# Three expert groups per attention step, VectorE for the emptying arithmetic, and expert-row loads split over two queues

**Trace summary.** How to read it: one execution, slowest core, us unless ns; L and a number is a source line. 1 busy time by engine, 2 the same in 40 slices (tenths; PEclk the granted TensorE clock), 3 DMA queues, 4 the chain that set the end, 5 groups by cost and what they waited for, 6 DMA issues and landing times.

```text
span 982.6 us, 23202 instructions
## 1 busy us (share of the span) xinstructions
PE 710.9 (72%) x6142; PEld 479.0 (49%) x6142; DVE 662.3 (67%) x1976; ACT 576.8 (59%) x1313; POOL 547.9 (56%) x895
## 2 busy tenths in 40 slices
PE   3279889888798888988888888888887765314510
PEld 1145555555465555655555565555554564214500
DVE  5288889888787778777788878878886333511113
ACT  1237778777577777777776777767665542202300
POOL 7122256566555555555766666576666476671055
PEclk8569999999899999999999999999999896656755
DMA  2635555555456666666776766667564365625732
GB/s 69 177 81 136 142 131 133 131 149 151 116 155 169 179 162 172 159 168 164 186 197 156 180 162 174 160 172 185 156 164 131 112 182 161 188 67 163 208 95 78
DMA packets 189568, 147.98 MB, mean 151 GB/s; under 512 B 20612, under 2 KB 173924, under 8 KB 189444
## 3 DMA queue, kind: packets, MB, share of 16 engines
q1 hardware_dynamic: 128516, 102.11, 40.6%
q10 hardware_dynamic: 52736, 27.59, 9.8%
q0 software_dynamic: 8192, 16.79, 6.4%
HBM read 84.91 MB, written 60.95 MB: 148 GB/s over the span
## 4 chain that ended last, share of the span: by engine, by line
PE 41%; DVE 15%; issue 13%; SPq 10%; DMA 7%; ACT 6%; POOL 3%; another core or an unknown queue 2%; ACTq 1%; DVEq 0%; POOLq 0%
PE mx_ps L1644 9%; PE st_ps L1679 8%; PE o_ps L1693 6%; DVE negmax L1271 6%; SPq L564 5%; PE st_ps L1785 4%; PE misc L1625 3%; DMA k_aug<-k_d 2%; POOL yg L812 2%; ACT pr L996 2%; PE misc L1702 2%; PE st_ps L1771 2%; DMA k_d<-parts 1%; PE misc L1719 1%
## 5 line engine op out<-in xcount | busy, mean ns | idle before, releaser
L1271 DVE TENSOR_REDUCE negmax<-mx_ps 128x2 f32<-128x512 f32 x512 | 340.9, 686 | 80.8 <-PE mx_ps L1644 56.1
L996 ACT ACTIVATE pr<-st_ps 128x512 f32<-128x512 f32 x512 | 289.9, 597 | 62.2 <-PE st_ps L1679 46.9
L1644 PE MATMUL mx_ps<-k_aug,q_aug 126*128 126x256 bf16 x1024 | 202.0, 281 | 56.8 <-DVE negmax L1271 33.2
L1679 PE MATMUL st_ps<-q_aug,k_aug 128*128 128x256 bf16 x1024 | 180.5, 279 | 12.7 <-ACT xsT L1032 9.2
L812 POOL DMA_INDIRECT yg<-ys_d,gidx x128 | 125.3, 979 | 87.1 <-DMA ys_d<-ys_sb 40.1
L797 POOL DMA_INDIRECT xs_d<-h,slot x128 | 129.4, 1011 | 65.2 <-DVE slot L1374 33.5
L1693 PE MATMUL o_ps<-pr,v_aug 128*32 128x256 f32 x2048 | 138.6, 388 | 30.5 <-issue 30.3
L1644 PEld LDWEIGHTS mx_ps<-k_aug,q_aug 126*128 126x128 bf16 x1024 | 79.6, 98 | 151.4 <-issue 144.5
L1679 PEld LDWEIGHTS st_ps<-q_aug,k_aug 128*128 128x128 bf16 x1024 | 99.2, 102 | 47.0 <-issue 31.5
L1693 PEld LDWEIGHTS o_ps<-pr,v_aug 128*32 128x32 f32 x2048 | 55.7, 109 | 79.7 <-issue 59.1
L1771 PE MATMUL st_ps<-ident,xs_sb 128*128 128x128 f32 x288 | 50.6, 308 | 60.0 <-DMA xs_sb<-xs_d 53.8
(11 more groups left out here) (156 smaller groups left out, 1211.9 us busy)
## 6 DMA issues: line engine op xcount, KB each, us to landing
xs_sb<-xs_d SPq DMA_DIRECT2D x288, 64.0 KB
ys_d<-ys_sb ACTq DMA_DIRECT2D x72, 256.0 KB
q_aug<-q_d SPq DMA_DIRECT2D x64, 192.0 KB
mod_o<-mod_d SPq DMA_DIRECT2D x32, 256.0 KB
bias_p<-bias_d SPq DMA_DIRECT2D x32, 200.0 KB
q_d<-parts SPq DMA_DIRECT2D x32, 192.0 KB
k_d<-parts SPq DMA_DIRECT2D x32, 192.0 KB
k_aug<-k_d SPq DMA_DIRECT2D x64, 96.0 KB
```

The source lines that it names most:

```text
L996: nc.scalar.activation(pr[:, h % PR], st_ps[score_bank(b, h)][:], ACT.Exp, scale=SCALE).then_inc(exp_d, 1)
L1271: v.tensor_reduce(negmax[:, :, h], mx_ps[h % 2][:], AX.X, ALU.max, negate=True).then_inc(mx_d, 1)
L1644: last = t_.matmul(mx_ps[h % 2][:, qc], q_aug[b.par][0:MROW, h, qc * P:(qc + 1) * P], k_aug[b.par][0:MROW, h, :], start=True, stop=True)
L1679: last = t_.matmul(st_ps[score_bank(b, h)][:, kc], k_aug[b.par][:, h, kc * P:(kc + 1) * P], q_aug[b.par][:, h, :], start=True, stop=True)
```

**Timings so far.**

- median of 3 runs: 982.79 us (981.39 to 997.81)
- profiled execution: 984.65 us, span 982.6 us
- busy PE / DVE / ACT / POOL: 72% / 67% / 59% / 56%
- chain that ended last: PE 41%, DVE 15%, issue 13%, SP's queue 10%, DMA 7%, ACT 6%, POOL 3%

**Reference program.**

```python
h = _layernorm(x) * (1 + ca) + sa
x = x + ga * attention(h)          # 16 heads of 8, q and k normalised, gate, softmax, Wo
h = _layernorm(x) * (1 + cb) + sb
rw = softmax(h @ router_w.T)       # 32 experts
vals, idx = top_k(rw, 2)
x = x + gb * sum_k(vals_k * (h @ W[idx_k]))
```

**Patch.**

- `PS` goes from 2 to 3, and the orders of PE, ACT and the score banks get a third place for a group in an attention step. By the schedule's formula chunks 0 to 2 then take five steps each (14-18, 20-24, 26-30), the fourth chunk has 6 groups in steps 33 and 34 and 9 in steps 35 to 37, and 19 batches in place of 16 are gathered within the steps.
- In the emptying steps ten small operations move from POOL to DVE, with the same waits.
- From the first emptying group on, SP loads two of a group's four units and ACT the other two; ACT issues its half for group g+4 behind its copy of group g. The first four groups of the last chunk are loaded in step 38.

```diff
-PS, PD = 2, 4
+PS, PD = 3, 4
...
+def shared(g):
+
+    return g >= G_DRAIN
...
-                rows = unit_values(mybir.EngineType.SP, chunk, local * UG, UG, ROWS_E - UR)
-                for k in range(UG):
+                n = UG // 2 if shared(g) else UG
+                rows = unit_values(mybir.EngineType.SP, chunk, local * UG, n, ROWS_E - UR)
+                for k in range(n):
                     sp.dma_start(xs_sb[:, g % XB, k, :], xs_d[chunk.set][bass.ds(rows[k], UR), :]).then_inc(xt_ld[g % XB], 16)
...
+                if s == LAST.hi + 6:
+                    for local in range(XB):
+                        load_group(LAST, LAST.base + local, local)
...
             def drain_step(s, ahead, b0, b1, b2, b3, b4, b5, b6, b7, b8):
 
                 if s == DRAIN:
                     scatter(b7, 3)
-                x_plus_bias(b4)
-                scale_wo(b4)
-                keep_slot(b7)
-                keep_weights(b8)
-                gather_in(s, 0)
-                chosen(b6)
-                keep_index(b6)
-                scale_ln2(b5)
-                shift_ln2(b5)
-                chosen_ranks(b6)
-                less_largest(b6)
-                gather_in(s, 1)
+                gather_in(s, 0, 1)
                 for k in range(TOPK * TB):
                     scatter(b6, k)
                 gather_in(s, 2, 3)
...
+            def load_half(chunk, g, local):
...
+                wait(act, xsT_ps, g - (XB - 1))
+                rows = unit_values(mybir.EngineType.Activation, chunk, local * UG + UG // 2, UG // 2, ROWS_E - UR)
+                for k in range(UG // 2):
+                    act.dma_start(xs_sb[:, g % XB, UG // 2 + k, :],
+                                  xs_d[chunk.set][bass.ds(rows[k], UR), :]).then_inc(xt_ld[g % XB], 16)
+
+            def load_behind(g):
+
+                for chunk in CHUNKS:
+                    local = g + XB - chunk.base
+                    if shared(g + XB) and 0 <= local < chunk.groups and not (chunk is LAST and local < XB):
+                        load_half(chunk, g + XB, local)
...
                 if i < len(groups_of(s)):
                     rows_in(groups_of(s)[i][0])
+                    load_behind(groups_of(s)[i][0])
```

More of the change, by code:

```diff
@@ L147, in ring_order @@
         heads(s - 3, [3])
-        if len(groups_of(s - 1)) > 1:
-            order.append(("out", groups_of(s - 1)[1][0]))
-        heads(s - 3, range(4, 8))
+        order.extend(("out", group) for group, _ in groups_of(s - 1)[2:])
+        heads(s - 3, range(4, 7))
         order.extend(("in", x) for x in g[:1])
-        heads(s - 3, range(8, 13))
+        heads(s - 3, [7, 8])
         order.extend(("out", x) for x in g[:1])
+        heads(s - 3, [9, 10])
+        order.extend(("in", x) for x in g[1:2])
+        heads(s - 3, [11, 12])
+        order.extend(("out", x) for x in g[1:2])
         heads(s - 3, [13, 14])
-        order.extend(("in", x) for x in g[1:])
+        order.extend(("in", x) for x in g[2:])
         heads(s - 3, [15])
@@ L552, in rows_complete @@
                 for i in range(2):
-                    sp.wait_ge(scat[i], 16 * TOPK * TB * chunk.hi // 2)
+                    sp.wait_ge(scat[i], 16 * TOPK * TB * ((chunk.hi + 1 - i) // 2))
                 sp.wait_ge(lead_st[chunk.set], 16 * lead_stores[chunk.set])
@@ L561, in load_group, with load_groups @@
                 wait(sp, xsT_ps, g - (XB - 1))
-                rows = unit_values(mybir.EngineType.SP, chunk, local * UG, UG, ROWS_E - UR)
-                for k in range(UG):
+                n = UG // 2 if shared(g) else UG
+                rows = unit_values(mybir.EngineType.SP, chunk, local * UG, n, ROWS_E - UR)
+                for k in range(n):
                     sp.dma_start(xs_sb[:, g % XB, k, :], xs_d[chunk.set][bass.ds(rows[k], UR), :]).then_inc(xt_ld[g % XB], 16)
-            def load_groups(s):
-                for g, local in groups_of(s):
+            def load_groups(s, lo, hi):
+                for g, local in groups_of(s)[lo:hi]:
                     load_group(GROUPS_IN[s][0], g, local)
@@ L586, in step @@
                 load_x_out(b4)
-                load_groups(s + 1)
+                load_groups(s + 1, 0, 1)
                 store_parts(b1)
+                load_groups(s + 1, 1, 2)
                 if combined_in(s - 2) is not None:
@@ L592, in step @@
                     final_loads(combined_in(s))
+                if s == LAST.hi + 6:
+                    for local in range(XB):
+                        load_group(LAST, LAST.base + local, local)
                 load_heads(b1, 0)
                 load_max_rows(b2)
+                load_groups(s + 1, 2, PD)
                 store_x1(b4)
             run(step)
-            b = COMBINED - 2
-            for local in range(LAST.groups):
+            stored = sum(at < STEPS - 2 for at in COMBINED_IN)
+            for n in range(COMBINED, stored + FB):
+                final_loads(n)
+            for local in range(XB, LAST.groups):
                 load_group(LAST, LAST.base + local, local)
[L602 to L612, removed]
+                if local % 2 == 1:
+                    final_store(stored)
+                    final_loads(stored + FB)
+                    stored += 1
+            for n in range(stored, NB):
                 final_store(n)
@@ L1032, in rows_in @@
                 nc.scalar.activation(xsT[g % XB][:], in_bank(g), ACT.Copy).then_inc(xsT_d, 1)
+            def load_half(chunk, g, local):
+                if local == 0:
+                    for i in range(2):
+                        act.wait_ge(scat[i], 16 * TOPK * TB * ((chunk.hi + 1 - i) // 2))
+                    act.wait_ge(lead_st[chunk.set], 16 * lead_stores[chunk.set])
+                    act.wait_ge(table_d, chunk.c + 1)
+                wait(act, xsT_ps, g - (XB - 1))
[8 more added lines that the diff above has]
+                        load_half(chunk, g + XB, local)
             def rows_back(g):
@@ L1063, in attention_step @@
                 high_part(b1)
-                group_back(s - 1, 1)
+                group_back(s - 1, 2)
                 exp_head(b3, 4)
                 exp_head(b3, 5)
-                group_stored(s - 1, 1)
+                group_stored(s - 1, 2)
                 middle_part(b1)
                 exp_head(b3, 6)
+                group_in(s, 0)
                 exp_head(b3, 7)
@@ L1072, in attention_step @@
                 past_first(ln1_normalise, b0)
-                group_in(s, 0)
                 ln2_normalise(b5)
                 exp_head(b3, 8)
+                group_back(s, 0)
                 gate_exp(b2)
@@ L1079, in attention_step @@
                 exp_head(b3, 10)
+                group_stored(s, 0)
+                group_in(s, 1)
                 past_first(h1_transposed, b0)
@@ L1083, in attention_step @@
                 exp_head(b3, 12)
-                group_back(s, 0)
+                group_back(s, 1)
                 exp_head(b3, 13)
                 exp_head(b3, 14)
-                group_stored(s, 0)
-                group_in(s, 1)
+                group_stored(s, 1)
+                group_in(s, 2)
                 max_rows(b2)
@@ L1108, in drain_step @@
                 group_in(s, 0)
+                on_transposed(b4)
                 group_in(s, 1)
-                on_transposed(b4)
                 group_back(s, 0)
+                h2_transposed(b5)
                 group_in(s, 2)
-                h2_transposed(b5)
                 group_stored(s, 0)
@@ L1123, in drain_step @@
                 group_stored(s, 3)
+                if s == LAST.hi + 6:
+                    for local in range(XB):
+                        load_half(LAST, LAST.base + local, local)
             def step(s, *batches):
@@ L1135, in _ @@
             rows_in(LAST.base)
+            load_behind(LAST.base)
             for local in range(LAST.groups):
@@ L1139, in _ @@
                     rows_in(g + 1)
+                    load_behind(g + 1)
                 rows_back(g)
@@ L1521, in attention_step, with x_plus_bias, scale_wo @@
                 logits_out(b5)
+            @of_batch
+            def x_plus_bias(b):
+                wait(dve, xo_ld[b.par], 32 * (b.nth + 1))
+                wait(dve, x1_done, b.n)
+                dve.wait_ge(xga_d, b.n)
+                v.tensor_tensor(xga[:], x_o[:, b.par], mod_o[:, b.par, 1:2, :].broadcast_to([P, TB, P]),
+                                ALU.add).then_inc(xga_d, 1)
+            @of_batch
+            def scale_wo(b):
+                wait(dve, xo_ld[b.par], 32 * (b.nth + 1))
+                wait(dve, wo_ps, b.n - 1)
+                dve.wait_ge(wob_d, b.n)
+                v.tensor_tensor(wo_b[:, b.par], wo[:], mod_o[:, b.par, 0, :], ALU.mult).then_inc(wob_d, 1)
@@ new lines, in scale_ln2, with shift_ln2 @@
+            @of_batch
+            def scale_ln2(b):
+                wait(dve, xh2_d, b.n + 1)
+                wait(dve, h2_d, b.n)
+                dve.wait_ge(h2a_d, b.n)
```

(87 more changed lines are left out.)

**After the run.** The edit cost 1.6% of the run time.

The changed kernel takes 1002.08 us against 985.44 us (medians of 10 runs each): slower by a ratio of 1.0163, 95% interval 1.012 to 1.0206, which is clear of 1 but leaves open whether it is over 2%. Its profiled execution has a span of 998.1 us where that of before had 982.6 us.

A forecast was written before the change was run, and what follows sets the result against it. The prediction took PE to bound the attention steps and SP's issuing the emptying steps, with slow last-chunk groups beside POOL's gathers behind them. Its sum was 982.8 - 9 - 20 - 5 = 949 us, range 922 to 978.

The forecast's parts named there:

- Three groups per step do the same groups in fewer steps; only the six groups that move from the emptying steps are added, about 9 us.: Attention steps: a group costs roughly 1.5 to 2 us; only six fourth-chunk groups, now in steps 33 and 34, add 9 us.
- TensorE sets the pace.: Attention steps: PE was taken as the limit, with steps of 19.9 us without groups, 25.8 and 23.5 us with two.
- SyncE's issuing sets the pace in the emptying steps; halving its share, with fewer groups there, saves 18 us.: Emptying steps: SP's loads cost 0.70 us each; half its share and 9 groups instead of 15 save some 18 us.
- The last chunk's groups overlap less with the gathers and share the issue: 25 us.: Behind the steps: less overlap with POOL's fourth-chunk gathers saves some 20 us, preloading four groups and shared issue perhaps 5.
- The rival of the prediction, 1005 us,: Third group costs some 2 us in each of 17 steps, end gains only 20 us; slower by over 2% had chance 0.08.

**Why the prediction was wrong.**

The forecast was 949 us, faster; the kernel takes 1002.08 us against 985.44 us before. The main cause is the new order of the attention steps. The change did not only add a third place for a group of expert rows: it also moved the first two groups' matmuls and copies to other places among the 16 heads, with which they share a ring of three score banks. With two groups per step in the new places the kernel took 1013.0 us; with TensorE's, ScalarE's and the banks' old orders put back in these steps it took 987.1 us, so the new order alone costs 26 us. These three orders were put back together, so the share of each isn't known. Nor does a run split them from the third group, which needs a new order. That TensorE waits there for banks and copies which ScalarE, working down its own list, has not yet delivered fits the timelines, but it is argued and not shown: over 19 steps with groups TensorE idled 16.4 us more, and the profile names no releaser for the waits that grew most. No run tried a fourth bank.

The Trainium skill's page "Perfetto Trace Analysis", section "Optimization Strategy", says that one gap which repeats on the engine that should be saturated can mean too few buffers for the next tile. The trace has such a gap: with two groups in the new places TensorE idled ahead of the expert products 38 times, 0.43 us each. But with the same three banks in the old order it came 16 times, 0.26 us each, so here the order set its size, whatever a further bank would have done.

Against the forecast, the spans of the profiled executions split like this. Up to the last copy of V (one per attention step; the last is in step 33) the forecast has only four more groups than before, some 6 us (42 in steps 14 to 32 instead of 38, by the schedule); measured are +43.7 us. From there to the first loads of the last chunk it has -15 us (two more groups, then the 18 us of SyncE's issuing); measured are +0.3. From those loads to the first gather of the last chunk it has -25 us; measured are -26.9. Behind that it has nothing; measured are -1.6. The sums are -34 and +15.5 us.

- *Three groups per step do the same groups in fewer steps; only the six groups that move from the emptying steps are added, about 9 us.* This step failed, and it is the one that decided. It priced the work that moves and put the new order of TensorE's and ScalarE's lists at nothing. The last copy of V came at 781.5 us instead of 737.8, 43.7 us later. With two groups per step in the new places it is already 25.7 us later, and the third group adds 18.0 us. Of these, 5.4 us lie in one step, where the row loads of the third chunk, which now starts two steps earlier, wait for lead rows that are still being zeroed; with these rows zeroed early the step was 24.8 us long instead of 30.2. The trace shows more of it: in steps 14 to 32 TensorE's waits for the heads' keys, which SyncE loads, grew from 4.1 us with two groups to 25.5 us with three (10.2 us of it in that one step), and TensorE was busy 10.2 us more. Beyond that one step no run takes these waits out, so their cause stays open.
- *TensorE sets the pace.* Not by its arithmetic alone. With the same two groups the new order made four steps 9.7 us longer, 6.6 us of it idle time. Leaving out three quarters of TensorE's work on twelve third groups saved 5.6 us, where the work itself is about 10 us, an estimate from 1.15 us of added busy time a group; cutting the loads of these groups to a sixteenth saved 1 us. A busy share of 88% (78.42 of 89.58 us before the change) did not say that arithmetic was the limit, and the 12% that were left did not say that there was room.
- *SyncE's issuing sets the pace in the emptying steps; halving its share, with fewer groups there, saves 18 us.* It failed too. With the old places and two groups, where the end has the same 15 groups as before, the last chunk's first loads came 118.7 us behind the last copy of V (864.54 - 745.82), against 101.9 us before: 17 us later, not earlier. With two groups in the new places it was 119.1 us. The changed kernel itself has nine groups there and 102.2 us. The trace of the old places with two groups shows where the time goes. With half of the loads SyncE stood waiting 22.8 us in all for TensorE to turn earlier rows, and its last load of the fourth chunk was out 94.8 us behind the copy (840.60 - 745.82), against 93.4 us before (831.24 - 737.84): these loads ended no earlier. Then it waited 20.3 us for the last chunk's table, which VectorE wrote at 863.33 us, 117.5 us behind the copy, where it was 99.3 us before (837.18). So the 17 us are a late table. What held it up is not shown; TensorE's and ScalarE's orders in the emptying steps, VectorE's added arithmetic and GpSimd's earlier gathers all changed together.
- *The last chunk's groups overlap less with the gathers and share the issue: 25 us.* Right in size: from the last chunk's first load to its first gather it took 73.4 us instead of 100.3 us, 26.9 us less, with 24 gathers of earlier batches in that stretch instead of 39. But with the old places and two groups this stretch was 17.3 us shorter too (83.0 us, 947.53 - 864.54) and the time was no better, since the first loads came 17 us later; how much of the gain comes from which part was not tested.
- *The rival of the prediction, 1005 us,* gave the time, by a third group that costs TensorE and the transfers 2 us more in each of 17 steps and by an end that gains 20 us. That it came so near is luck: more than half of what the attention steps lost, 25.7 of 43.7 us, comes without a third group.

The sum by runs: +26 us for the new places (987.1 to 1013.0), -11 us for the third group with its shorter end (1013.0 to 1002.1), and the rest of the change with two groups per step, the end and SyncE's order, worth nothing (ratio 1.0039 with an interval from 0.9993 to 1.0084).

**What to carry to other kernels.**

A new order of several engines' lists is not free even while its new slot stays empty: run the new order with the old amount of work first, since here that alone cost 26 us. For every item in a ring of buffers look at what stands in the releasing engine's list ahead of its release, above all where an item moves nearer to it. And when a stage starts earlier, list everything that it waits for that was always ready before.

**What was not expected of the hardware.**

Three groups instead of two in the new places lengthened steps 14 to 17 by 0.5 us each, though TensorE was busy 4.6 us more over the four steps (86.11 against 81.52 us): its idle time fell from 17.4 to 14.6 us, so part of the third group's work went into waits that were there already. And with half of the expert-row loads on ScalarE's queue, SyncE's last load of the fourth chunk went out no earlier (94.8 us behind the last copy of V, against 93.4 us before), and SyncE waited 22.8 us for TensorE in those steps.
